# FFN input transposed by DMA instead of on TensorE, and one output weight loaded to another place

### What does this kernel compute?

```
z   = ln(x) * w1 + b1
qk  = silu(z @ Wqk.T);  four heads qk * gamma + beta, rotated (rope)
v   = silu(z @ Wv.T);   gate = silu(z @ Wg.T)           # 2048 wide
out = gate * (relu(q k' / 64 + bias)**2 @ v  +  lq @ (lk' @ v / 2048))
x2  = x + ln(ln(out @ Wo.T + bo) * w2 + b2)              # Wo: 1024 x 2048
y2  = ln(x2)
h   = gelu(y2 @ fq(Wfc).T + bfc + 2 * (y2 @ Afc.T) @ Bfc.T)    # 4096 wide
res = x2 + ln(h @ fq(Wproj).T + bproj + 2 * (h @ Aproj.T) @ Bproj.T)
```

### Which lines change?

The FFN input is transposed by 16 DMA transposes, issued by SyncE, each from a 128 x 1024 tile of Z2 to the eight 128 x 128 blocks of Y, each waited for before the next is issued. They stand in SyncE's order ahead of the ninth staging load of the weight stream (n == 8). The matmuls, the copies by ScalarE and their semaphores are gone; Z2's two buffers are now freed by the DMA. The two last normalisation steps move on ScalarE: step 17 stands before the first GELU and step 18 right behind it. The fourth load of Wo goes to WOL, the place of the transposed keys LKT (free once their last product with the values is done), is issued ahead of the load of BFCT, and the first quantised tile of Wproj, whose place overlaps WOL, waits for the last output tile.

```diff
+    WOL = at("WOL", 4096, BF16, RW + 32 * KB)
@@ wo_at
-        w = WC if ei < 12 else WA
+        w = WC if ei < 12 else WOL
@@ sync engine
             for n in range(4, len(order)):
+                if n == 8:
+                    for u in range(NT):
+                        sp.wait_ge(z2ev_s, u + 1)
+                        o = (u // 8) * 8192
+                        y3 = Y[:, o:o + 8192].rearrange(
+                            "p (c k) -> p c k", c=8)
+                        sp.dma_start_transpose(
+                            out=y3[:, :, (u % 8) * 128:(u % 8 + 1) * 128],
+                            in_=Z2[:, (u % 2) * 1024:(u % 2 + 1) * 1024]
+                        ).then_inc(y2t_s, 16)
+                        sp.wait_ge(y2t_s, 16 * (u + 1))
                 kind, i = order[n - 4]
@@ gpsimd
+            g.wait_ge(lkvmm_s, 8)
+            g.dma_start(out=WOL[:, :], in_=wo_h[3]).then_inc(wo3_s, 16)
             g.wait_ge(vmm_s, 64)
             g.dma_start(out=BFCT[:, :], in_=bfct_h).then_inc(lor_s, 16)
-            g.wait_ge(gmm_s, 64)
-            g.dma_start(out=WA[:, :], in_=wo_h[3]).then_inc(wo3_s, 16)
@@ tensor engine
-            def z2_transpose(u):
-                pe.wait_ge(z2ev_s, u + 1)
-                if u:
-                    pe.wait_ge(y2ev_s, u)
-                for c in range(ND):
-                    m = pe.matmul(PP[3][:, c * 128:(c + 1) * 128],
-                                  Z2[:, (u % 2) * 1024 + c * 128:
-                                     (u % 2) * 1024 + (c + 1) * 128],
-                                  IDENT, start=True, stop=True)
-                m.then_inc(y2mm_s, 1)
@@
             for t in range(5, NT):
                 wo_tile(t)
-                z2_transpose(t - 5)
             pe.wait_ge(lor_s, 32)
-            pe.wait_ge(y2ev_s, 11)
+            pe.wait_ge(y2t_s, 16 * 8)
             lora1(0)
             for o1 in range(NF):
                 ffn1(0, o1)
-                if o1 in (0, 1, 3, 5, 7):
-                    if o1 == 0:
-                        pe.wait_ge(t1ev_s, 1)
-                    z2_transpose(11 + (o1 + 1) // 2)
             pe.wait_ge(late_s, 32)
-            pe.wait_ge(y2ev_s, 16)
             lora2(0)
@@ before lora1(1), in the second FFN product
+                    pe.wait_ge(y2t_s, 16 * NT)
@@ scalar engine, ln_step, ahead of the write of Z2
                     if u >= 2:
-                        a.wait_ge(y2mm_s, u - 1)
+                        a.wait_ge(y2t_s, 16 * (u - 1))
@@ scalar engine
             for i in range(NT):
-                if i >= 5:
-                    y2_out(i - 5)
                 ln_step(i)
             a.wait_ge(qs_s, 1)
             lora1_out(0)
             ln_step(16)
+            ln_step(17)
             h_out(0, 0)
-            y2_out(11)
-            ln_step(17)
-            h_out(0, 1)
-            y2_out(12)
             ln_step(18)
-            h_out(0, 2)
-            h_out(0, 3)
-            y2_out(13)
...
+            for o1 in range(1, 8):
+                h_out(0, o1)
             for o1 in range(8, NF):
                 h_out(0, o1)
@@ vector engine, quant_pj
+                if i == 0:
+                    v.wait_ge(womm_s, NT)
                 if i == 8:
                     v.wait_ge(olnev_s, NT)
                 if i == 12:
                     v.wait_ge(womm_s, NT)
-                    v.wait_ge(y2mm_s, NT)
+                    v.wait_ge(y2t_s, 16 * NT)
```

More of the change, by code:

```diff
@@ L280, in build_nc @@
     st_s = [sm("x2_stored%d" % i) for i in range(3)]
+    y2t_s = sm("z2_transposed")
     x2l_s = [sm("x2_tile0"), sm("x2_tile1")]
@@ L297, in build_nc @@
     womm_s = sm("wo_tile_mm")
-    y2mm_s = sm("y2T_mm")
     t1mm_s = sm("lora1_mm")
@@ L317, in build_nc @@
     z2ev_s = sm("z2_out")
-    y2ev_s = sm("y2T_out")
     t1ev_s = sm("lora1_out")
@@ L1028, in ln_step @@
                                  scale=LA[:, o + 2:o + 3]).then_inc(z2ev_s, 1)
[L1030 to L1036, removed]
             def h_out(h, o1):
```

### What does the profiler show before the change?

One profiled execution on the slowest core, in us unless ns is written; L12 is line 12 of the kernel. 1 busy time (PEld: TensorE's weight loads), 2 busy tenths in 40 slices (PEclk: granted clock), 3 DMA queues, 4 the chain that ended last, 5 costly groups with the idle time before them and its releaser, 6 DMA issues.

```text
span 1009.0 us, 13708 instructions; the slowest of 8 cores (999.3 to 1009.0 us)
## 1 busy us (share of the span) xinstructions
PE 941.4 (93%) x4992; PEld 432.9 (43%) x4992; DVE 509.3 (50%) x878; ACT 341.0 (34%) x451; POOL 64.6 (6%) x105
## 2 busy tenths in 40 slices
PE   1699999999999969999989999999999999999993
PEld 1344444444445434444434444444444444444441
DVE  7677564624615445888867666705214444012221
ACT  2766642232232202467684323102113232311110
POOL 5001000000000000111110000001000000000000
PEclk9899999999999989999989999999999999999997
DMA  7744288495864498233339777912114453001111
GB/s 166 195 108 124 62 195 227 149 233 110 252 153 139 74 151 112 43 73 63 64 79 289 251 247 241 300 44 95 63 63 138 144 146 105 1 32 63 55 40 42
DMA packets 36371, 129.45 MB, mean 128 GB/s; under 512 B 4688, under 2 KB 5328, under 8 KB 34768
## 3 DMA queue, kind: packets, MB, share of 16 engines
q1 hardware_dynamic: 25920, 92.42, 29.5%
q0 software_dynamic: 10096, 36.01, 19.4%
q10 hardware_dynamic: 288, 0.14, 0.1%
HBM read 134.66 MB, written 12.58 MB: 146 GB/s over the span
## 4 chain that ended last, share of the span: by engine, by line
PE 87%; DVE 5%; DMA 3%; ACT 2%; issue 2%; DVEq 0%; POOL 0%; SPq 0%; ACTq 0%; POOLq 0%
PE PP L775 22%; PE PP L814 22%; PE PP L557 11%; PE PP L540 10%; PE PP L627 9%; PE PP L574 3%; PE PP L593 2%; DMA WA<-wo 2%; PE PP L600 1%; DVE ST L1116 1%; PE PP L791 1%; DVE ST L1118 1%; PE PP L674 1%; DVE ZX L1156 1%; PE PP L745 1%
## 5 line engine op out<-in xcount | busy, mean ns | idle before, releaser
L775 PE MATMUL PP<-Y,WB 128*128 128x512 bf16 x1024 | 229.3, 382 | 0.5 <-ACT H L1042 0.5
L814 PE MATMUL PP<-WPJ,H 128*128 128x512 bf16 x896 | 197.8, 379 | 0.0
L775 PEld LDWEIGHTS PP<-Y,WB 128*128 128x128 bf16 x1024 | 98.3, 98 | 122.2 <-issue 10.6
L814 PEld LDWEIGHTS PP<-WPJ,H 128*128 128x128 bf16 x896 | 87.4, 98 | 106.3 <-issue 1.3
L1042 ACT ACTIVATE H<-PP,COLS,QS 128x1024 bf16<-128x1024 f32 x64 | 73.7, 1201 | 141.1 <-PE PP L791 141.1
L1303 DVE TENSOR_SCALAR STG<-STG,QS 128x1024 f32<-128x1024 f32 x96 | 72.1, 751 | 87.1 <-PE PP L775 77.1
L1116 DVE BATCH_NORM_STATS2 ST<-PP 128x6 f32<-128x512 f32 x32 | 22.1, 692 | 165.0 <-PE PP L822 146.7
L1274 DVE TENSOR_TENSOR U<-PP,U 128x512 bf16<-128x512 f32 x64 | 42.8, 691 | 99.9 <-ACT U L924 68.2
L1257 DVE TENSOR_REDUCE MXP<-STG 128x1 f32<-128x1024 f32 x64 | 75.7, 1211 | 20.1 <-DMA STG<-wfc 12.2
L916 ACT ACTIVATE V<-PP 128x512 bf16<-128x512 f32 x64 | 38.0, 595 | 95.1 <-PE PP L540 94.7
L924 ACT ACTIVATE U<-PP,COLS 128x512 bf16<-128x512 f32 x64 | 44.0, 687 | 63.3 <-PE PP L557 63.3
(11 more groups left out here) (151 smaller groups left out, 1012.1 us busy)
## 6 DMA issues: line engine op xcount, KB each, us to landing
STG<-wfc SPq DMA_DIRECT2D x96, 512.0 KB, 4.7
STG<-wpj SPq DMA_DIRECT2D x64, 512.0 KB, 5.4
STG<-x SPq DMA_DIRECT2D x16, 512.0 KB, 9.1
out<-OUT POOLq DMA_DIRECT2D x16, 512.0 KB, 3.0
XB<-x POOLq DMA_DIRECT2D x16, 256.0 KB, 4.5
scr_x<-XB POOLq DMA_DIRECT2D x16, 256.0 KB, 4.6
X2T<-scr_x POOLq DMA_DIRECT2D x16, 256.0 KB, 4.0
WA<-wv POOLq DMA_DIRECT2D x2, 1024.0 KB, 13.1
```

What stands on the lines that cost most here:

```text
L775: m = pe.matmul(ps[:, nh * 512:(nh + 1) * 512], WF[:, (o1 % 4) * 1024 + c * 128: (o1 % 4) * 1024 + (c + 1) * 128], y_at(h, c, nh * 512, 51 ...
L814: pe.matmul(ps[:, nh * 512:(nh + 1) * 512], H[:, f * 1024 + i * 128: f * 1024 + (i + 1) * 128], wpj_at(f)[:, nh * 512:(nh + 1) * 512], sta ...
```

### How fast was the old version?

| what | value |
|---|---|
| median of 3 runs (lowest, highest) | 1009.28 us (1007.6, 1030.75) |
| the profiled execution's own time | 1010.54 us |
| its span, slowest core (all: 999.3 to 1009.0) | 1009.0 us |
| TensorE matmul busy | 941.4 us, 93% |
| VectorE, ScalarE busy | 509.3 us, 341.0 us |
| mean granted TensorE clock of the cores | 0.977 to 0.984 |
| from one output tile to the next in the steady stretch, TensorE (448.81 to 456.59) | 7.78 us |
| the same on VectorE (496.45 to 504.05) | 7.60 us |

### Did it help?

Faster: a run takes 0.76% less time than it did.

The changed kernel takes 0.9924 of the time before (95% interval 0.9895 to 0.9953), some 7.7 us less of about 1009. The profiled execution took 1002.36 us, with spans of the cores from 995.1 to 1000.7 us (before: 999.3 to 1009.0).

The account below looks back on a forecast made before the run. The kernel was taken as bound by TensorE nearly everywhere. The weight's place (7 us) and the passage (3 us) summed to 10 us less of 1009, giving 999 us, range 990 to 1045.

Parts of the forecast that it names:

- The weight's place: Start of the output projection: the fourth output weight can start 5.3 us sooner, ahead of another load; 7 us taken back.
- The transposes between the output tiles: Output tiles: 16 transposes cost TensorE 0.45 us each; eleven lie where VectorE paces, most of those 5 us lost again.
- The passage: Output projection into first FFN product: 3.64 us PSUM-copy wait goes, fourth FFN tile waits for first GELU; 3 us kept.
- The unknown: DMA transposes: under about 7.6 us each they hide; at 3 us over a tile, 48 us added, about 1045 us.

### Why was the prediction right, and where its sum was off?

The forecast was 999 us against 1009, and the measured ratio of 0.9924 makes 1001.6 us of that. The main cause of what was gained is the new place of the fourth output weight: alone it took 5.2 us off a core (median of all cores, 1004.2 to 999.0), of 6.8 us for both parts. The main cause of why so little came of taking 8 us of matmuls off TensorE is VectorE, which had been only 2% faster per tile than TensorE and became the pace at once: its last norm steps stand ahead of the GELU for which the fourth FFN tile waits.

- **The weight's place was forecast to give 7 us.** The mechanism was right. TensorE's wait for that weight was 3.3 to 9.5 us by core in the kernel before (median 6.3) and is 0 to 1.9 us after; on the slowest cores the load was issued 3.9 us sooner, where 5.3 was reckoned, and took 4 us less until TensorE went on. There was a second gain without a term: after the long wait the eight matmuls on that weight took 3.57 us at a granted clock of 0.50, and 1.89 us now. The 7 us was mis-sized because it was read from the slowest core, whose wait of 9.48 us was the longest of the eight. On the metric, the slowest core, the place alone gave 3.1 us and a ratio of 0.9983 whose interval includes 1, for in some executions a core waited up to 16.5 us for staged FFN weights just ahead of the norm steps. Cores of kernels with the weight in its old place had such waits too (12.02 us at the longest), so this is not shown to be a price of the new place.
- **The transposes between the output tiles were forecast to be nearly lost, since VectorE is the real pace.** Right, and the strongest point. On cores without a late load or a slow clock, TensorE came to the end of the stage 124.3 us after its start on the fourth output weight with the transposes and 118.0 us without, 6.3 us sooner; VectorE began its last statistics at 123.33 and 122.95 us, 0.4 us sooner. With the weight in its new place, DMA copies in place of the matmul transposes took 1.4 us off a core (999.0 to 997.6); with the second norm's multiplication and addition left out on VectorE in both kernels, they took off 6.6 us (998.2 to 991.6). The forecast was a shade too strong on one word: in the kernel before, VectorE was close behind TensorE but not the pace, for leaving out the same two operations there left the ratio at 0.9996 and took 1.2 us off a core.
- **The passage was forecast to keep 3 us, with the wait for a PSUM copy replaced by one for the first GELU.** The wait came as described: the GELU ended at 515.7 us and the fourth FFN tile waited 6.49 us for it. The size was about 1.5 us too large: all that the removed transposes gave, passage and stage together, was 1.4 to 1.6 us on the median core. Putting the first GELU back ahead of the normalisation step, with copies in place of the transposes, moved the wait one FFN tile on and cost a core 1.4 us.
- **The unknown was the DMA transpose.** It was said to hide if it stays under 7.6 us. It took 5.2 us in the median of the slowest core (3.1 to 7.4) and up to 8.1 us on others, and ScalarE idled on no core ahead of a write of Z2, so single ones longer than a tile were hidden too. The last transposes did hold up the weights queued behind them, 0.2 to 5.4 us by core at the seventh FFN tile. That was foreseen but had no price. Plain copies, at 3.0 us, took some 1.6 us off the stretch from the fourth to the tenth FFN tile, but the whole kernel did not show it (997.6 against 997.2 us for a core).

The sum 7 + 3 = 10 was thus 5.2 + 1.6 = 6.8 us for a core, measured one by one and as a whole. On the slowest core, where the metric is taken, the two parts alone gave 3.1 and 1.3 us, both parts with copies for the transposes 5.2, and the whole change 6 to 8 us; these differences are known only to within 2 to 6 us, so nothing beyond the sum for a core is shown there. That the metric moved by 7.7 us, and not by 6.8, may be such scatter.

It might be thought that the lighter TensorE is a cushion against late loads. The traces speak against it. With the transposes on TensorE, a fourth FFN weight quantised 19.7 us after TensorE's start on the output weight put VectorE's last statistics at 133.2 us instead of 123.3, counted from the same start; with copies, one quantised 19.4 us after it put them at 133.0 instead of 123.0. Both lost 10 us. A delay of 11.0 and of 10.5 us cost nothing. Each is one core of one execution.

TensorE's clock went down in the passage, but took little there. After waits of 2.53 and 6.49 us the granted clock was 0.68 and 0.55 of full in the next stretches of the changed kernel, a mix of its two levels of 1.2 and 2.4 GHz, and back at 1.00 afterwards. Columns: stretch, length, busy time (instructions) of PE, PEld, DVE, ACT and POOL, granted clock, DMA share, GB/s.

```profile
504.00:509.40 5.40, 5.37 (x20) 1.92 (x16) 4.78 (x10) 2.92 (x5) 0.80 (x2) 0.68 0.82 152
509.40:515.80 6.40, 0.00 (x0) 0.00 (x0) 3.50 (x11) 5.60 (x8) 1.62 (x3) 0.90 0.53 112
515.80:522.00 6.20, 6.14 (x16) 2.10 (x16) 4.95 (x8) 5.44 (x6) 0.00 (x0) 0.55 0.69 172
522.40:529.40 7.00, 7.00 (x36) 3.05 (x32) 0.00 (x0) 2.30 (x2) 0.00 (x0) 1.00 0.52 143
```

Sixteen matmuls took 5.31 and 6.31 us there instead of 3.63. The first loss was free: on another core the same sixteen took 3.63 us and the wait for the GELU behind them 8.18 us, and on both cores the fourth tile began 11.80 us after the third. The second loss lies ahead of the wait of 1.85 us for the seventh tile's weight, so on this core it too ended in a wait that the weight alone set. The kernel before lost more, at the output weight (the same columns):

```profile
378.90:382.40 3.50, 3.50 (x9) 1.25 (x10) 0.00 (x0) 0.00 (x0) 0.00 (x0) 0.50 0.88 18
```

That was 1.7 us, and in the passage 2.4 us more (32 matmuls in 9.52 us for about 7.1, after a wait of 3.64). The prediction had no term for either.

### What carries over to other kernels?

Before work is taken off the busiest engine in a pipelined stage, compare the times per tile of both engines in that stage: here 7.78 against 7.60 us, so no more than 0.18 us of the 0.45 us per tile could show until the other engine was relieved as well. Read a wait from all cores, not from the slowest alone, for that one shows it at its worst, and count what the matmuls after the wait cost beside the wait itself. And where the slowest of eight cores is hit by a load that comes late now and then, its median says little about a part worth a few us: compare the median core too.

### What did the runs show of the hardware?

- A DMA transpose of 128 x 1024 bf16 from SBUF to SBUF took 5.2 us to land (3.1 to 7.4) in the median of the slowest core and 5.2 to 6.0 on the eight cores (8.1 at the longest), a plain copy of the same data 3.0 to 3.3 us (5.6 at the longest), and SyncE spent 1.22 against 0.59 us on the issue of one. The Trainium skill, page "Advanced Engine Details and Errata", section "X-Bar Transpose (TRN2)", says that transpose DMAs on trn2 are as fast as regular ones; at this size and under this load they were not. On TensorE the same tile took 0.45 us, and 1.0 us more on ScalarE for the copy out of PSUM.
- The 16 transposes added 16,896 packets under 512 B (4,688 to 21,584), 1,056 for each tile. Plain copies into the same places added 16,640 (to 21,328), so nearly all of them come with the 256-byte pieces and not with the transposing.
- The Trainium skill, page "VectorE: DVE Perf Modes", section "The three transpose paths", gives 1309 ns for one 128 x 128 block by DMA. Eight blocks in one instruction took 5.2 us here, 0.65 us a block; one block by itself was not tried.
- TensorE's granted clock was 0.50 for the eight matmuls after a wait of 9.48 us (3.57 us) and 1.00 for the same eight after one of 1.34 us (1.89 us).
- Staging loads land very unevenly. A load of 512 KB that takes 4.9 us in the median took 26.4 us while the output weight, the load behind it and other staging loads were under way, and on which core such a delay fell changed from one profiled kernel to the next.
